# The first quarter of x loaded in two token halves, with three value passes over the first four tiles

### What is the reference?

```python
q, k, v = x @ Wq + bq, x @ Wk + bk, x @ Wv + bv
logits  = where(causal, -inf, q @ k.T)            # (T, T)
probs   = softmax(logits, axis=queries) / 32      # over axis 1, the query axis
y = layernorm(x + (x + probs @ v))
s = y @ Win + bin_                                # 64 features
h = relu(s[..., None] * W1 + b1)                  # 64 x 16
g = einsum('tmh,mh->tm', h, W2) + b2
z = layernorm(y + (y + g @ Wout + bout))
```

### Which lines change?

A new input `xa` holds the first 512 tokens of x once more, as two halves of 256 tokens; one load of it (128x512, 256 KB as before) has two feature chunks of 256 tokens. The queue now brings one load of the first half and then two chunks of Wv, four times over, and behind them the four loads of the second half. The passes over the first four tiles become three: tiles 0 and 1 with Wv's first column half, tiles 2 and 3 with that half, and all four tiles with the second half. The number and the size of the loads, of the casts and of the matmuls stay as they were.

```diff
+    xa_h = din("xa", [2, 4, 128, 512])
...
-            def vpass(b, vt):
+            def vpass(b, vt, tiles=(0, 1, 2, 3)):
                 for kc in range(NDC):
-                    landed(b, vt, kc)
-                    for i in range(4):
+                    landed(b, vt, kc, tiles[0])
+                    for i in tiles:
...
-            def landed(b, vt, kc):
+            def landed(b, vt, kc, i):
                 if b == 0:
                     if vt == 0:
-                        t.wait_ge(vX0, kc + 1)
+                        t.wait_ge(vX0, 2 * i + kc // 2 + 1)
                     t.wait_ge(aWv, 8 * vt + kc + 1)
...
-            for b in range(4):
+            vpass(0, 0, (0, 1))
+            vpass(0, 0, (2, 3))
+            vpass(0, 1)
+            for b in range(1, 4):
                 for vt in range(2):
                     vpass(b, vt)
...
-            for kc in range(NDC):
-                v.wait_ge(sX0[kc], 16)
-                v.tensor_copy(xT3[:, kc, 0:512], x0f[:, kc * 512:(kc + 1) * 512]).then_inc(vX0, 1)
+            for n in range(8):
+                h, q = n // 4, n % 4
+                v.wait_ge(sX0[n], 16)
+                v.tensor_copy(xT3[:, 2 * q:2 * q + 2, h * 256:h * 256 + 256],
+                              x0f[:, n * 512:(n + 1) * 512].rearrange("p (c t) -> p c t", c=2)
+                              ).then_inc(vX0, 1)
...
-            for kc in range(NDC):
-                s.dma_start(out=wvf[:, kc * D:kc * D + 512],
-                            in_=wv_h[0, kc, :, :]).then_inc(sWv[0][kc], 16)
-                s.dma_start(out=x0f[:, kc * 512:(kc + 1) * 512],
-                            in_=xt_h[0, kc, :, :]).then_inc(sX0[kc], 16)
+            for q in range(4):
+                s.dma_start(out=x0f[:, q * 512:(q + 1) * 512],
+                            in_=xa_h[0, q, :, :]).then_inc(sX0[q], 16)
+                for kc in (2 * q, 2 * q + 1):
+                    s.dma_start(out=wvf[:, kc * D:kc * D + 512],
+                                in_=wv_h[0, kc, :, :]).then_inc(sWv[0][kc], 16)
+            for q in range(4):
+                s.dma_start(out=x0f[:, (4 + q) * 512:(5 + q) * 512],
+                            in_=xa_h[1, q, :, :]).then_inc(sX0[4 + q], 16)
...
+        m["xa"] = np.ascontiguousarray(
+            xfull[b, 0:512].reshape(2, 256, 4, 2, 128).transpose(0, 2, 4, 3, 1)
+            .reshape(2, 4, 128, 512))
```

### What did one profiled run look like?

How to read it: one execution, slowest core, us unless ns; L and a number is a source line. 1 busy time by engine, 2 the same in 40 slices (tenths; PEclk the granted TensorE clock), 3 DMA queues, 4 the chain that set the end, 5 groups by cost and what they waited for, 6 DMA issues and landing times.

```text
span 326.9 us, 5853 instructions; the slowest of 8 cores (325.3 to 326.9 us)
## 1 busy us (share of the span) xinstructions
PE 300.7 (92%) x2020; PEld 149.5 (46%) x2053; DVE 156.3 (48%) x372; ACT 152.3 (47%) x329; POOL 18.7 (6%) x35
## 2 busy tenths in 40 slices
PE   2689999999999999999999999999999988999960
PEld 0134444434466474445444455455455444554430
DVE  1143334440011013445675775674673675667675
ACT  3357000000521333355656766765755765766544
POOL 0003980000000000000000000000000000000000
PEclk9999999999999999999999999999999999999995
DMA  5998999999800870000001231131132131111114
GB/s 122 309 337 287 148 153 165 161 158 165 131 2 2 250 265 2 0 2 1 0 2 64 67 129 64 66 128 67 65 131 69 62 128 67 53 41 40 63 66 192
DMA packets 16254, 34.54 MB, mean 106 GB/s; under 512 B 2465, under 2 KB 4641, under 8 KB 16226
## 3 DMA queue, kind: packets, MB, share of 16 engines
q1 hardware_dynamic: 10016, 25.44, 23.5%
q0 software_dynamic: 6208, 8.73, 18.4%
q10 hardware_dynamic: 2, 0.00, 0.0%
HBM read 34.50 MB, written 8.39 MB: 131 GB/s over the span
## 4 chain that ended last, share of the span: by engine, by line
PE 80%; DVE 7%; issue 4%; DMA 3%; SPq 3%; ACT 2%; DVEq 1%; ACTq 0%
PE ps L526 16%; PE ps L570 16%; PE ps L236 15%; PE ps L542 12%; PE ps L279 9%; PE ps L349 4%; DMA P_sb<-xt 3%; PE ps L600 2%; PE ps L590 2%; SPq L467 2%; DVE xs_sb L719 1%; PE ps L362 1%; SPq L469 1%; DVE HT_sb L748 1%; PE ps L554 1%
## 5 line engine op out<-in xcount | busy, mean ns | idle before, releaser
L236 PE MATMUL ps<-wv_sb,xT_sb 128*128 128x512 bf16 x251 | 59.0, 390 | 5.4 <-DVE xT_sb L381 3.8
L570 PE MATMUL ps<-V_sb,P_sb 128*128 128x512 bf16 x262 | 62.0, 379 | 0.9 <-issue 0.5
L526 PE MATMUL ps<-xT_sb,Kp_sb 128*128 128x512 bf16 (+3 forms) x312 | 60.6, 346 | 0.5 <-issue 0.2
L542 PE MATMUL ps<-xT_sb,B_sb 128*128 128x512 bf16 x188 | 43.2, 379 | 0.6 <-DVE xs_sb L719 0.3
L236 PEld LDWEIGHTS ps<-wv_sb,xT_sb 128*128 128x128 bf16 x256 | 24.7, 99 | 40.1 <-issue 13.2
L915 ACT ACTIVATE HT_sb<-ps,b1x_sb,w1c_sb 128x128 bf16<-128x128 f32 x80 | 29.6, 459 | 28.2 <-PE ps L584 28.2
L526 PEld LDWEIGHTS ps<-xT_sb,Kp_sb 128*128 128x128 bf16 x320 | 29.3, 98 | 27.1
L570 PEld LDWEIGHTS ps<-V_sb,P_sb 128*128 128x128 bf16 x272 | 25.6, 98 | 29.4
L458 ACT ACTIVATE B_sb<-ps 128x1024 bf16<-128x1024 f32 x8 | 7.9, 1026 | 60.9 <-PE ps L279 60.9
L387 DVE TENSOR_TENSOR V_sb<-ps,bvb_sb 128x512 bf16<-128x512 f32 x32 | 19.9, 684 | 31.6 <-PE ps L236 31.6
L868 ACT ACTIVATE P_sb<-ps,eb_sb 128x1024 bf16<-128x1024 f32 (+7 forms) x24 | 20.7, 862 | 19.2 <-DVE eb_sb L685 19.1
(11 more groups left out here) (110 smaller groups left out, 245.3 us busy)
## 6 DMA issues: line engine op xcount, KB each, us to landing
xs_sb<-x SPq DMA_DIRECT2D x16, 512.0 KB, 4.5
z<-xs_sb SPq DMA_DIRECT2D x15, 512.0 KB, 2.8
Kp_sb<-wv SPq DMA_DIRECT2D x16, 256.0 KB, 9.7
P_sb<-xt SPq DMA_DIRECT2D x16, 256.0 KB, 10.4
xT_sb<-xt POOLq DMA_DIRECT2D x8, 256.0 KB, 11.3
wkT_sb<-wkT POOLq DMA_DIRECT2D x8, 256.0 KB, 22.9
wqT_sb<-wqT POOLq DMA_DIRECT2D x8, 256.0 KB, 23.9
P_sb<-wvT POOLq DMA_DIRECT2D x1, 2048.0 KB, 44.0
```

Of the source, the lines that this page charges most:

```text
L236: return t.matmul(ps[:, k * 1024 + vt * 512:k * 1024 + vt * 512 + 512], xT[:, kc * T + tt * 128:kc * T + tt * 128 + 128], wv[:, kc * D + v ...
L526: ins = t.matmul(ps[:, BASE[k] + s0:BASE[k] + s0 + sw], Kp[:, kc * T + jc * 128:kc * T + jc * 128 + 128], xT[:, kc * T + i0 + s0:kc * T + ...
L542: ins = t.matmul(ps[:, k * 1024 + h * 512:k * 1024 + h * 512 + 512], B[:, kc * D + oc * 128:kc * D + oc * 128 + 128], xT[:, kc * T + nt * ...
L570: ins = t.matmul(ps[:, k * 1024 + vt * 512:k * 1024 + vt * 512 + 512], P[:, o:o + 128], V[:, jc * VS + vt * 512:jc * VS + vt * 512 + 512], ...
```

### How fast was the old version?

| | |
|---|---|
| time, median of 3 runs | 328.57 us (328.08 to 328.70) |
| profiled execution's own time | 328.53 us |
| its span on the slowest core | 326.9 us (cores 325.3 to 326.9) |
| TensorE matmul busy | 300.7 us, 92% of the span |
| VectorE, ScalarE busy | 156.3 us, 152.3 us |
| matmuls of the values (L236) | 251 recorded, 59.0 us busy |
| idle of TensorE just before L236 | 5.4 us, 3.8 of it ended by the cast of x |
| mean granted TensorE clock | 0.986 of full |

### Faster or slower?

The edit cost 0.52% of the run time.

The changed kernel takes 330.33 us (median of 7, 329.30 to 331.55), the kernel before 328.32 us beside it (median of 7, 328.08 to 328.76). The ratio is 1.0052, 95% interval 1.0036 to 1.0067: slower by about 0.5%.

The account below looks back on a forecast made before the run. The load queue sets the pace up to 20.8 us, then TensorE is the bound up to 130 us. Lateness from load order and slow rate, 0.5 + 1.1 = 1.6 us, gives 330.2 us, range 328.6 to 332.0.

Parts of the forecast that it names:

- The rate term: Tiles 2 and 3, first pass: TensorE may still be at the slow rate, half their 16 matmuls costing 1.7 us; likeliest 1.1.
- The order term: End of loading: the last four loads are all x, four matmuls each; TensorE falls behind and ends at 22.1 us, 0.5 late.
- Nothing later takes it back: After the first x loads, up to 130 us: TensorE is the bound, so the 0.5 us lateness stays to the end.
- the strongest way to the other side: Early value passes: full rate by 14 us as before, only the last load's four matmuls left behind 20.8 us; 328.6 us.

### Why was the prediction right, and what it had wrong in size?

The forecast was 330.2 us, slower, by two terms: 0.5 us because the last four loads are all x and each leaves four matmuls, and 1.1 us because TensorE, less busy early, would still be at its slow rate for part of tiles 2 and 3. Measured were 330.33 us against 328.32 (ratio 1.0052, 1.0036 to 1.0067), and in a later comparison 329.13 against 328.52 (1.0026, 1.0000 to 1.0052). Direction and reason hold; both terms were too large, two gains were missed, and one loss was not foreseen.

That 330.2 us lies so near to 330.33 is in part luck. The forecast added 1.6 us; the first comparison gave 2.0 us and the later one 0.6 us for the same kernel. The errors of the sum, told below, have both signs. Nor do the terms read from the traces add up to the difference of the times: both profiled executions of the changed kernel are the shortest of their sets, their mean over the eight cores' spans lies 0.4 and 0.6 us below that of all executions, and what makes the others longer was not seen.

**The main cause that the runs show is TensorE's rate in the first 20 us.** While Wv arrives, the new order gives TensorE two matmuls per chunk instead of four, so it reaches 2.4 GHz later or drops back to 1.2. In the kernel before, the trace puts the full rate at 12.0 to 15.5 us on the eight cores. In the changed kernel it came at 16.4 to 18.9 us on six, and two cores that had it at 11.6 and 11.7 us fell back to a granted 0.50 at 15 us, for 3.4 and 6.8 us; in its second profile it came at 13.7 us on one core and at 16.9 to 19.6 us on seven. With two discarded matmuls added per chunk, and the same loads and passes, it came at 9.7 to 12.8 us on all eight, and the kernel took 328.56 us (ratio to before 1.0009, 0.9977 to 1.0041). From the other side, the old kernel with only its first pass held back, to 13.7 to 14.5 us on five cores of its profile, took 330.67 us (1.0093, 1.0057 to 1.0129).

How much of the loss this cause explains is shown for the mean over the cores only. On one chip the changed kernel took 329.13 us and with the discarded matmuls 328.87 us, which the scatter doesn't tell apart. The mean of the eight cores' spans was 325.93 us before, 326.52 changed and 326.11 with the discarded matmuls: they take back 0.41 us (standard error 0.16) of the 0.59 that the change costs this mean core.

The Trainium skill, "TensorE: Matmul & The Clock Gate", Part 1, says that "the default state is throttled, and activity releases the throttle"; the extra matmuls, with which the full rate came at 9.7 to 12.8 us and not at 16.4 to 18.9, agree.

**The rate term was sized too large, at 1.1 us.** From the start of the last cast of x to the start of the last group of V's evacuations, mean of eight cores, the kernel before needs 49.69 us (profiled once). An evacuation is VectorE's step that takes a finished tile of values out of the accumulator. The changed kernel was profiled twice and needs 51.04 us and 50.48 us; with the extra matmuls, also profiled twice, it is 49.91 and 50.00. The two profiles that come from the same chip give 0.48 us for the rate (50.48 - 50.00). The other two give 1.13 us (51.04 - 49.91), of which the stretch at 0.81, below, is 0.58 (1.16, 1.34, 1.09 and 1.09 us on four cores, over eight). So the mean core loses about half of what was forecast. The time, however, is that of the slowest of eight cores, and there it is more: on the core that fell back to 0.50 tile 2 was done 4.60 us after the last cast began, on the same core with the extra matmuls 2.00 us.

Changed kernel, core 2, VectorE's timeline (the last cast of x, then the evacuations of tiles 0 and 1, then of 2 and 3), and after it the same with the extra matmuls:

```profile
18.20 0.43 DVE L386 CAST xT_sb<-P_sb 128x512 bf16<-128x512 f32 x1 [0.44 <-DMA P_sb<-xa]
18.54 1.28 DVE L394 TENSOR_TENSOR V_sb<-ps,bvb_sb 128x512 bf16<-128x512 f32 x2
22.80 1.29 DVE L394 TENSOR_TENSOR V_sb<-ps,bvb_sb 128x512 bf16<-128x512 f32 x2 [2.98 <-PE ps L237]
```

```profile
18.37 0.43 DVE L391 CAST xT_sb<-P_sb 128x512 bf16<-128x512 f32 x1 [0.34 <-DMA P_sb<-xa]
18.71 1.28 DVE L399 TENSOR_TENSOR V_sb<-ps,bvb_sb 128x512 bf16<-128x512 f32 x2
20.37 1.29 DVE L399 TENSOR_TENSOR V_sb<-ps,bvb_sb 128x512 bf16<-128x512 f32 x2 [0.37 <-PE ps L237]
```

**The order term was sized too large, at 0.5 us.** At the full rate what is left of it is 0.22 and 0.31 us (49.91 and 50.00 less 49.69).

**"Nothing later takes it back" was nearly true, but something earlier did.** Behind the values the changed kernel's mean core needs 0.35 us less (257.06 against 257.41 us), nearly all in the last 5 us; the forecast had put that at nothing, and why it is so was not tested. The larger gain comes before. The last cast of x begins at 18.60 us in the changed kernel (mean of eight cores) and at 18.36 in the second profiled execution, against 19.20 before: 0.6 to 0.8 us of gain that the forecast didn't have. It is still sixteen loads of 256 KB that have to land. Why they land earlier was not tested.

**The stretch at 0.81 was not foreseen, and there is a loss without it.** In the first profile the four cores of one die ran at a granted 0.81 for 6.1 to 6.5 us between 24 and 33 us. On core 4 this cost 1.16 us: the last two tiles of the first column half to the next group of V's evacuations took 6.84 us and the group after that 7.70, on an undisturbed core 6.47 and 6.91.

VectorE's timeline in the changed kernel, core 4 and then core 1:

```profile
21.71 1.29 DVE L394 TENSOR_TENSOR V_sb<-ps,bvb_sb 128x512 bf16<-128x512 f32 x2 [0.96 <-PE ps L237]
28.55 2.48 DVE L394 TENSOR_TENSOR V_sb<-ps,bvb_sb 128x512 bf16<-128x512 f32 x4 [5.54 <-PE ps L237]
36.25 2.48 DVE L394 TENSOR_TENSOR V_sb<-ps,bvb_sb 128x512 bf16<-128x512 f32 x4 [5.22 <-PE ps L237]
```

```profile
21.61 1.29 DVE L394 TENSOR_TENSOR V_sb<-ps,bvb_sb 128x512 bf16<-128x512 f32 x2 [0.63 <-PE ps L237]
28.08 2.48 DVE L394 TENSOR_TENSOR V_sb<-ps,bvb_sb 128x512 bf16<-128x512 f32 x4 [5.19 <-PE ps L237]
34.99 2.48 DVE L394 TENSOR_TENSOR V_sb<-ps,bvb_sb 128x512 bf16<-128x512 f32 x4 [4.42 <-PE ps L237]
```

In the second profiled execution no core had it, and in that comparison the changed kernel's mean core was still 0.59 us slower than before. It may be the larger part of why the first comparison came out at 2.0 us and the later one at 0.6, but that is not shown: over the first seven executions that die's cores were 0.9 us longer than the other's (327.51 against 326.62), over nine in the later comparison 0.1 us (326.57 against 326.46), and in the one profile of the kernel before 0.3 us. Whether the change calls the stretch forth stays open, since the kernel before was profiled only once, without it.

**What the forecast called the strongest way to the other side didn't happen:** it needed the full rate by 14 us, as before, and six of eight cores had it at 16.4 us or later (in the second profile seven at 16.9 us or later).

The layout of the loads is ruled out as a cause of this size: loads of the same shape, in an order that ends with Wv, and one pass over four tiles took 328.14 us (ratio 1.0006, 0.9977 to 1.0035).

### What carries over to other kernels?

Work that fills TensorE's waits while data arrives can be worth more than its own time, since here it also brought the clock up; a reordering that spreads the same matmuls more thinly over the loading phase can pay later, at half rate, when the data is there. Where that can't be avoided, matmuls whose result is thrown away, in stretches where TensorE waits for loads anyway, are worth a try: here they took back 0.41 of 0.59 us of the mean core. When the time is that of the slowest of eight cores, compare the spans of all cores and the clock of each: on one core the first tiles were done 2.6 us later than with the discarded matmuls (4.60 against 2.00 us after the last cast), where the mean core lost about 0.5 us. And a single comparison of a change of this size can mislead: the same kernel was 2.0 us slower in one and 0.6 us in another.

### What did the runs show of the hardware?

- TensorE's clock fell back without a long pause: on two cores of the changed kernel it rose at 11.6 and 11.7 us and was at a granted 0.50 again from 15 us, after TensorE had been busy for 4.01 of the 6 us from 9 to 15 on one of them, with no wait between chunks over 1.04 us. In the kernel before, waits of up to 1.66 us between chunks of four matmuls brought no such fall on any core.
- A granted 0.81 can come and go within 6.1 to 6.5 us: two cores of one die from 24.0 to 30.1 us and 24.2 to 30.3, the other two from 26.3 to 32.8 and 26.5 to 33.0, while TensorE was busy throughout. The Trainium skill, "TensorE: Matmul & The Clock Gate", Part 1, describes a peak-current limiter that takes a whole die to 13/16 once three of its cores run dense matmuls and "holds it while the load lasts". The level agrees (0.81); that it holds is not what this profile shows, since the load went on and the clock was at 1.00 again, and in six other profiles with eight busy cores it didn't appear.
